# A transformer layer with two FFNs: the first of a gate's three sums is issued one step ahead of the other two

**Profile.** The page is one execution under the profiler, slowest core; times in us unless marked ns, Lnnn a source line. Parts: engine busy times, 40 slices in busy tenths (PEclk is TensorE's granted clock), DMA queues, the critical chain, the costliest instruction groups (busy, mean ns, idle before and its releaser), DMA issues. The chain is left out here.

```text
span 1101.8 us, 18552 instructions
## 1 busy us (share of the span) xinstructions
PE 1016.0 (92%) x6343; PEld 485.0 (44%) x6343; DVE 891.2 (81%) x1870; ACT 697.0 (63%) x1305; POOL 488.1 (44%) x591
## 2 busy tenths in 40 slices
PE   7578989999999999999999999999999999899886
PEld 5334334444444444444444454444444444334334
DVE  4567888898988888898988888898988888878623
ACT  2102767676676767676676768676676767666761
POOL 6443546356281826355371817365372706220200
PEclk9767999999999999999999999999999999979998
DMA  2211112021212112021212112020212111110000
GB/s 59 62 48 41 52 30 70 13 57 44 57 36 56 46 34 68 14 65 35 57 36 57 46 38 64 20 69 26 56 36 57 36 44 48 34 39 12 2 10 10
DMA packets 32733, 46.39 MB, mean 42 GB/s; under 512 B 9409, under 2 KB 11073, under 8 KB 32641
## 3 DMA queue, kind: packets, MB, share of 16 engines
q1 hardware_dynamic: 31200, 44.27, 14.0%
q10 hardware_dynamic: 1440, 0.95, 0.3%
HBM read 5.21 MB, written 4.19 MB: 9 GB/s over the span
## 5 line engine op out<-in xcount | busy, mean ns | idle before, releaser
L590 DVE TENSOR_REDUCE neg_max<-max_ps 128x1 f32<-128x512 f32 x1024 | 666.8, 682 | 127.5 <-PE max_ps L752 124.4
L506 ACT ACTIVATE probs<-exp_ps 128x512 f32<-128x512 f32 x1000 | 543.1, 596 | 201.9 <-PE exp_ps L740 200.9
L752 PE MATMUL max_ps<-k_op,q_op 32*128 32x512 f32 x1024 | 334.3, 507 | 9.0 <-DVE neg_max L590 8.1
L740 PE MATMUL exp_ps<-q_op,k_op 32*128 32x512 f32 x1000 | 318.4, 499 | 14.6 <-ACT probs L506 14.5
L768 PE MATMUL pv_ps<-probs,v_aug 128*32 128x512 f32 x2048 | 276.3, 612 | 4.6 <-ACT probs L506 4.6
L740 PEld LDWEIGHTS exp_ps<-q_op,k_op 32*128 32x128 f32 x1000 | 128.2, 182 | 270.5 <-ACT probs L506 201.3
L752 PEld LDWEIGHTS max_ps<-k_op,q_op 32*128 32x128 f32 x1024 | 134.4, 185 | 28.0 <-DVE neg_max L590 23.9
L472 POOL TENSOR_TENSOR v_aug<-v_rows,b_v 128x128 f32<-128x128 f32 x64 | 27.2, 460 | 247.6 <-PE pv_ps L768 247.6
L446 POOL TENSOR_SCALAR var_eps<-mean_var 128x4 f32<-128x4 f32 x48 | 11.4, 238 | 281.9 <-DVE mean_var L654 281.9
L800 PE MATMUL dense_ps<-w_downT,hid 128*128 128x128 f32 x768 | 101.9, 283 | 6.4 <-DVE hid L633 4.8
L558 ACT ACTIVATE tanh<-dense_ps 128x512 f32<-128x512 f32 x96 | 57.4, 598 | 68.6 <-PE dense_ps L793 65.5
(11 more groups left out here) (135 smaller groups left out, 1108.1 us busy)
## 6 DMA issues: line engine op xcount, KB each, us to landing
q_op<-q_hi SPq DMA_DIRECT2D x128, 64.0 KB
k_op<-k_hi SPq DMA_DIRECT2D x120, 64.0 KB
x_in<-L_attn_x SPq DMA_DIRECT2D x16, 256.0 KB, 2.7
k_swapped<-k_plain SPq DMA_DIRECT2D x32, 128.0 KB, 2.0
q_swapped<-q_plain SPq DMA_DIRECT2D x32, 128.0 KB, 2.0
q_op<-q_lo SPq DMA_DIRECT2D x64, 64.0 KB
out<-y_out SPq DMA_DIRECT2D x16, 256.0 KB, 2.0
k_op<-k_lo SPq DMA_DIRECT2D x60, 64.0 KB
```

What stands on the lines that cost most here:

```text
L506: nc.scalar.activation(probs[:, t, hs, :], exp_bank(n)[:], ACT.Exp).then_inc(exp_done, 1)
L590: nc.vector.tensor_reduce(neg_max[x // PAIR_TILES][:, t, 4 * half + hs:4 * half + hs + 1], max_ps[m % N_MAX][:], AX_X, ALU.max, negate=Tru ...
L740: nc.tensor.matmul(exp_bank(n)[:], operand["k"][b % 2][head_strip(hs), g, tile(t)], operand["q"][b % 2][head_strip(hs), g, :], start=True, ...
L752: nc.tensor.matmul(max_ps[m % N_MAX][:], operand["q"][b % 2][head_strip(hs), g, tile(t)], operand["k"][b % 2][head_strip(hs), g, :], start ...
```

**Starting point.**

| | before |
|---|---|
| median of 3 runs | 1105.01 us (1101.49 to 1106.08) |
| profiled execution, its own time | 1105.23 us |
| its span in the profile | 1101.8 us |
| TensorE, busy | 1016.0 us, 92% |
| VectorE, busy | 891.2 us, 81% |
| ScalarE, busy | 697.0 us, 63% |
| GpSimd, busy | 488.1 us, 44% |
| VectorE's maximum, idle before it | 127.5 us, of it 124.4 us for TensorE's scores |
| ScalarE's exp, idle before it | 201.9 us, of it 200.9 us for TensorE's scores |
| mean granted clock of TensorE | 0.964 of full speed |

**Task.**

```python
def ffn(x):                                   # hidden width 384, weights int32 / 127
    gate = einsum('bsd,hd->bsh', x, wg)
    up = einsum('bsd,hd->bsh', x, wu)
    return einsum('bsh,dh->bsd', silu(gate) * up, wd)

def attn(x):                                  # 16 heads of 8, rotary q and k
    q, k, v = split(x @ qkv_w.T + qkv_b)
    a = softmax(rope(q) @ rope(k).T * 8 ** -0.5)
    return (a @ v).reshape(B, L, 128) @ proj_w.T + proj_b

x = x + 0.5 * ffn(layernorm(x))
x = x + attn(layernorm(x))
x = x + 0.5 * ffn(layernorm(x))
```

**Modification.** A gate becomes two entries of the list: gateTop, its first matmul, and gate, the other two. In the first FFN gateTop of tile 0 stands one step ahead of its gate, that of tile 1 in the same step, that of tile 2 where the whole gate stood, while gate moves one step back to its up. In the second FFN all three stand one step ahead of their gate. The silu and hid of tile 2 stand half a step later in both. The wait for the bank goes with gateTop.

```diff
-    ("gate1", 0, -69), ("up1", 0, -69), ("silu1", 0, -68.5), ("hid1", 0, -68),
-    ("gate1", 1, -67), ("up1", 1, -67), ("silu1", 1, -66.5), ("hid1", 1, -66),
-    ("gate1", 2, -66), ("up1", 2, -65), ("silu1", 2, -65), ("hid1", 2, -64.5),
+    ("gateTop1", 0, -70), ("gate1", 0, -69), ("up1", 0, -69), ("silu1", 0, -68.5), ("hid1", 0, -68),
+    ("gateTop1", 1, -67), ("gate1", 1, -67), ("up1", 1, -67), ("silu1", 1, -66.5), ("hid1", 1, -66),
+    ("gateTop1", 2, -66), ("gate1", 2, -65), ("up1", 2, -65), ("silu1", 2, -64.5), ("hid1", 2, -64),
...
-    ("gate2", 0, 49), ("up2", 0, 49), ("silu2", 0, 49.5), ("hid2", 0, 50),
-    ("gate2", 1, 51), ("up2", 1, 51), ("silu2", 1, 51.5), ("hid2", 1, 52),
-    ("gate2", 2, 52), ("up2", 2, 53), ("silu2", 2, 53), ("hid2", 2, 53.5),
+    ("gateTop2", 0, 48), ("gate2", 0, 49), ("up2", 0, 49), ("silu2", 0, 49.5), ("hid2", 0, 50),
+    ("gateTop2", 1, 50), ("gate2", 1, 51), ("up2", 1, 51), ("silu2", 1, 51.5), ("hid2", 1, 52),
+    ("gateTop2", 2, 52), ("gate2", 2, 53), ("up2", 2, 53), ("silu2", 2, 53.5), ("hid2", 2, 54),
...
-WARM = {("gate1", 0, 0): 2, ("xT2", 0, 0): 3, ("xT3", B - 1, 0): 6, ("gate2", B - 1, 0): 2}
+WARM = {("gateTop1", 0, 0): 2, ("xT2", 0, 0): 3, ("xT3", B - 1, 0): 6, ("gateTop2", B - 1, 0): 2}
...
+                elif what.startswith("gateTop"):
+                    n = {"1": "1", "2": "3"}[what[-1]]
+                    st = ("gate" + what[-1], b, x)
+                    k = bank(st)
...
+                    if x == 0:
+                        pe.wait_ge(split_ready[n], b + 1)
+                    wait(pe, dense_read[k], USE[st] // N_DENSE)
+                    nc.tensor.matmul(dense_ps[k][:], w_hi["gate"][:, tile(x)], hi[n][:], start=True, stop=False)
                 elif what.startswith(("gate", "up")):
...
                     for m, (a, c) in enumerate(((w_hi, hi), (w_hi, lo), (w_lo, hi))):
-                        ins = nc.tensor.matmul(dense_ps[k][:], a[w][:, tile(x)], c[n][:], start=(m == 0), stop=(m == 2))
+                        if w == "up" or m > 0:
+                            ins = nc.tensor.matmul(dense_ps[k][:], a[w][:, tile(x)], c[n][:], start=(m == 0), stop=(m == 2))
                     ins.then_inc(dense_ready, 1)
```

More of the change, by code:

```diff
@@ L113, in number_uses @@
         what, b, x = st
-        if what in DENSE_USERS and not (what.startswith("down") and x % 2):
+        if what.startswith("gateTop"):
+            use["gate" + what[-1], b, x] = len(use)
+        elif what in DENSE_USERS and not what.startswith("gate") and not (what.startswith("down") and x % 2):
             use[st] = len(use)
@@ L117, in number_uses @@
             done[(what, b, x - 1) if what.startswith("down") else st] = len(done)
-        if what.startswith("gate"):
+        if what in ("gate1", "gate2"):
             gate[st] = len(gate)
@@ L552, in run @@
                     nc.scalar.copy(oT[:], pv_ps[:]).then_inc(o_copied, 1)
-                elif what.startswith("gate"):
+                elif what in ("gate1", "gate2"):
                     wait_dense(act, st)
@@ L724, in run @@
                     k = bank(st)
-                    wait(pe, dense_read[k], USE[st] // N_DENSE)
+                    if what not in ("gate1", "gate2"):
+                        wait(pe, dense_read[k], USE[st] // N_DENSE)
                 if what == "exp":
@@ L783, in run @@
                     transposes(st, lambda t: x_hat[n][:, t, :])
+                elif what.startswith("gateTop"):
+                    n = {"1": "1", "2": "3"}[what[-1]]
+                    st = ("gate" + what[-1], b, x)
+                    k = bank(st)
+                    if (what, b, x) == ("gateTop1", 0, 0):
+                        pe.wait_ge(weights_ready, 6)
+                        pe.wait_ge(weights_lo, 2)
+                    if x == 0:
+                        pe.wait_ge(split_ready[n], b + 1)
+                    wait(pe, dense_read[k], USE[st] // N_DENSE)
+                    nc.tensor.matmul(dense_ps[k][:], w_hi["gate"][:, tile(x)], hi[n][:], start=True, stop=False)
                 elif what.startswith(("gate", "up")):
```

**Effect.** Slower: a run takes 1.6% more time than it did.

| | before | after |
|---|---|---|
| median | 1104.82 us (4 runs) | 1121.45 us (4 runs, 1116.58 to 1127.72) |
| ratio | | 1.0158, 95% interval 1.0103 to 1.0214 |
| profiled execution, its own time | 1105.23 us | 1116.58 us |
| its span | 1101.8 us | 1114.6 us |
| mean granted clock of TensorE | 0.964 | 0.968 |

The kernel became slower by 16.6 us, about 1.04 us for each of the 16 batches. The clock doesn't explain it: in every stretch of 100 us from 200 to 900 us it was 1.00 in both profiles. Outside them it differs (between 900 and 1000 us 0.93 before and 0.98 after), and the two profiled executions themselves lie only 11.35 us apart.

What follows compares the result with a forecast made beforehand. The prediction took TensorE and VectorE to limit the kernel in turns around the change. Its terms summed to about -0.2 us a batch, -3 us in 16 batches: 1102 us, with 1093 to 1111 us in 8 cases of 10.

Steps and rivals of the forecast that it cites:

- The first tiles win 0.1 to 0.2 us each: For each of a batch's two first gates, one sum fills a 0.30 us stall; 0.1 to 0.2 us off.
- The second tile of the second FFN gets a new wait of 0.4 us: Second FFN's second gate: wait of about 0.4 us, offset by 0.3 us stall and part of hid's wait; about zero.
- The third tile's scores come 0.5 us earlier: Third gates: scores about 0.5 us earlier end VectorE's 0.32 us idleness and shrink the next score pair's 0.40 us wait.
- Silu and hid half a step later: Third tile: silu and hid behind one more maximum; first FFN's down waits for hid, about +0.25 us; second FFN, -0.1 us.
- The way to the other side: Second FFN's transpose and both downs held up 0.4 us each, odd steps winning nothing: about 0.6 us a batch, 1115 us.

**Why the prediction was wrong.**

The main cause: with the third gate finished a step later, the change also moved the third tile's silu and hid half a step later in VectorE's order, behind one more maximum whose score TensorE makes only after the gate and up sums. Down, the FFN's last product on TensorE, needs that hid: over the span TensorE waited 20.8 us for hid at down where it had waited 4.8 us. With only these four entries put back, and every matmul where the change has it, the kernel took 1097.82 us instead of 1121.45 us (the kernel before took 1104.82 us, and 1104.32 us in the runs beside that one). Whether the late silu or the late hid costs more by itself was not tried.

The forecast was no change (1102 us, 1093 to 1111 us), from about -0.2 us a batch. It was +1.03 us in a stretch of the steady part (the gates, ups and downs of both FFNs, at a granted clock of 1.00). Its steps:

- *The first tiles win 0.1 to 0.2 us each, as a sum fills a stall behind the PV.* The mechanism was right and the size small: 0.06 us in the second FFN, 0.09 us in the first. The stall of 0.30 us is gone and the run of sums is shorter by 0.23 us, but the sum holds TensorE for 0.43 us where it went, not for 0.34 us. With all of the third tile as before and the other splits kept, the kernel took 1103.43 us, ratio 0.9995 (0.9983 to 1.0008).
- *The second tile of the second FFN gets a new wait of 0.4 us and gives up as much.* The wait came, 0.41 us at a time, and cost 0.14 us in the stretch where I had zero.
- *The third tile's scores come 0.5 us earlier, which ends VectorE's idleness of 0.32 us and shrinks the wait of the next score pair.* Both happened: the two maxima begin 0.41 us sooner behind the gate, and the next score pair no longer waits. But the idleness came back as 0.45 us, ahead of the maximum that now stands before silu.
- *Silu and hid half a step later cost +0.25 us in the first FFN and -0.1 us in the second.* This is the step that failed, by its sizes: +0.72 and +0.34 us from the third gate to down. The prediction has the maximum ahead of silu, but no wait of VectorE for its score. That wait is the 0.45 us: the score stands behind the sums on TensorE, and from the start of its matmul to the start of the maximum another 0.56 us go by (600.92 to 601.48). In the first FFN the two maxima come 0.41 us sooner, but from them to the next maximum 1.74 us go by, 0.53 us more than there were from them to silu before, and that maximum takes 0.60 us: silu begins 0.72 us later behind the gate (3.39 us, where it was 2.67). So silu waits for TensorE, and TensorE's down then waits for hid. In the second FFN the late silu and hid made TensorE wait 0.41 us at the transpose and 0.20 us at down, set in part against the 0.40 us for which the next score pair no longer waits: with silu and hid put back, the third gate to down took 4.68 us there, where it took 5.08 before and 5.42 with the change.
- *The way to the other side (silu and hid hold up the transpose and both downs, 1115 us).* The waits that it names are the ones that came; the prediction held them to be the less likely way. In that stretch TensorE waited 0.41 us at the second FFN's transpose and 0.20 and 0.96 us at the two downs, and where that sentence had 0.6 us a batch, 1.03 us were measured, although the first tiles won a little, which it had left out.

That one maximum should hold up silu at all is a matter of order. VectorE in the trace took the score, the silu, the next score and the hid in the order of the list: it was idle until the score could be read at 601.48 us, though the tanh had ended at 601.22 us. The Trainium skill, PSUM — Partial Sum Buffer, section Engine vs sequencer instructions, says that the queues of ScalarE, VectorE and GpSimd are strict FIFO (first in, first out). The traces agree: with silu ahead of that maximum it began 2.57 us behind the gate instead of 3.39 us.

The split of the third gate itself was no loss. With silu and hid left in place it took the kernel from 1103.43 us (third gate whole, the other splits kept) to 1097.82 us. Four of the ten runs behind the last number were slower, 1108.12 us and more, at a lower granted clock; in the part of the traces where the clock was 1.00 ten batches took 610.87 us, against 615.73 us with the third gate whole. From the third gate to down it took 0.40 us less than before in the second FFN and 0.09 us less in the first: 7.8 us in 16 batches, against 6.5 us between 1104.32 and 1097.82.

**What to carry to other kernels.**

When an item moves in a static order, ask of each engine separately what must follow it: here the matmuls could move, while silu and hid had to stay where they were, and waited only 0.23 us for the later tanh. An item that is put behind "one more" of something can cost more than that thing's own time if that thing's input comes from the engine that later waits for the item: 0.60 us of maximum cost 0.72 us on TensorE although its other maxima came 0.41 us sooner. Between two waits of an engine the longer total need not be the costly one: TensorE's gates waited 26.8 us for silu in the fastest of these kernels too. The spacing of the engine's instructions over the same stretch of two kernels tells, and here it added up to 16.5 us where 16.6 us was measured.

**What the runs showed of the hardware.**

At a granted clock of 1.00 a gate that ran whole spaced its matmuls by 0.34 us behind the first and by 0.23 us after that (580.27, 580.61 and 580.84 in the kernel before); a single gate sum behind a PV held TensorE for 0.43 us until the next scores (569.54 to 569.97 in the changed kernel). Moving a sum out of a gate therefore gave back 0.23 us there and cost 0.43 us where it went; for the third tile the number of such switches was the same as before. The records of the matmuls inside a gate are 0.39 to 0.40 us long, those behind a switch between score and dense matmuls 0.49 to 0.50 us. The Trainium skill, TensorE: Matmul & The Clock Gate, section Single matmul latency, gives (398 + N) / 2.4 ns for a single bf16 matmul at the high clock, which is 379 ns for 512 columns, an estimate from that page. The records inside a gate lie near it and those behind a switch 0.11 us above; but the matmuls here are fp32r (a 32-bit type) and stand in a stream, and the profile models the ends of their records, so no run here tests the formula.
